# Attention scores from q and k as two scaled fp16 parts in one stack of 98 rows, with masks, scale and first norm's weights prepared beside the neighbour product

### What does this kernel compute?

```python
h = features @ neigh_W.T
h = adj @ h / (adj.sum(axis=1, keepdims=True) + 1.0)
z = concatenate([features, h], axis=-1) @ lin_W.T
...
h = rmsnorm(x, ln1_w)
q, k, v = heads(h @ wq.T), heads(h @ wk.T), heads(h @ wv.T)   # 4, 2, 2 heads of 32
q = q * cos + rotate_half(q) * sin
k = k * cos + rotate_half(k) * sin
scores = where(causal, q @ k.T / sqrt(32), -1e30)
y = softmax(scores) @ v
x = x + y @ wo.T
```

### What does the change do?

- q and k are split into two fp16 parts instead of three bf16 ones. Each head has one stack: q as high, high, low, k as high, low, high (96 rows), and two more rows for the maximum. A score tile is one matmul of 96 or 98 rows, and the mask's matmul on the diagonal. The part left out is the product of the two low parts.
- The weights of q and k are divided by a product of two powers of two, one below their own largest entry and one below that of the norm's weights; the exponential's scale, now read from a register, undoes it.
- In head splitting GpSimd keeps the addition alone, ScalarE makes one copy of 96 rows per unit and stores the values, and VectorE subtracts on 32 rows, two units behind; the buffers of q are four instead of three.
- The masks, the loads of the q and k weights and of the first norm's weights, and the scale are moved into the neighbour product; its ring keeps four places, and GpSimd reduces over the partitions there.

```diff
+MAX_UNIT = 2.0 ** 15
...
+                if u == NR:
+                    sp.dma_start(T.wqk[:, :, :, :], T.D["wqk"].rearrange("c (h r m) -> c h r m", h=NHEAD + NKV,
+                                                                         r=2)).then_inc(head_weights, 16)
+                    sp.dma_start(T.ln1_w[:, :], T.D["ln1"].broadcast_to([P, P])).then_inc(head_weights, 16)
...
+        @block.gpsimd
+        def _(pool):
+            pool.wait_ge(masks_zeroed, 3)
+            nc.gpsimd.affine_select(out=T.ident16[:, :], in_=T.ident16[:, :], compare_op=ALU.not_equal, fill=1.0,
+                                    base=0, pattern=[[-1, P]], channel_multiplier=1)
...
+            nc.gpsimd.affine_select(out=T.past_queries[:, :, :], in_=T.past_queries[:, :, :], compare_op=ALU.is_ge,
+                                    fill=-1e30, base=0, pattern=[[-P, TPG], [1, G]], channel_multiplier=-1)
+            pool.wait_ge(top_ready, 2)
+            nc.gpsimd.partition_all_reduce(top[:, 2:4], top[:, 0:2], P, RMAX).then_inc(top_of_all, 1)
...
+            def prepare(u):
+                w = T.wqk[:, :, :, :].rearrange("c h r m -> c (h r m)")
+                if u == 2:
+                    nc.vector.memset(T.ident16[:, :], 0.0).then_inc(masks_zeroed, 1)
+                if u == 3:
+                    nc.vector.memset(T.future_keys[:, :, :], 0.0).then_inc(masks_zeroed, 1)
+                if u == 4:
+                    nc.vector.memset(T.past_queries[:, :, :], 0.0).then_inc(masks_zeroed, 1)
+                if u == 10:
+                    dve.wait_ge(head_weights, 32)
+                    nc.vector.tensor_reduce(top[:, 0:1], w, AX.X, ALU.max, apply_absolute_value=True).then_inc(top_ready, 1)
+                    nc.vector.tensor_reduce(top[:, 1:2], T.ln1_w[:, :], AX.X, ALU.max,
+                                            apply_absolute_value=True).then_inc(top_ready, 1)
+                if u == 14:
+                    dve.wait_ge(top_of_all, 1)
+                    s.done(nc.vector.tensor_scalar(top[:, 2:4].bitcast(I32), top[:, 2:4].bitcast(I32), 0x7F800000, None,
+                                                   ALU.bitwise_and))
...
+                    s.mark(nc.vector.reciprocal(top[:, 1:2], top[:, 0:1]))
+                    s.done(nc.vector.tensor_tensor(T.score_unscale[:, :], top[:, 0:1], top[:, 0:1], ALU.mult))
+                    s.mark(nc.vector.tensor_scalar(T.score_unscale[:, :], T.score_unscale[:, :],
+                                                   float(1.0 / np.sqrt(np.float32(HD))), None, ALU.mult))
+                    s.done(nc.vector.tensor_scalar(w, w, top[:, 1:2], None, ALU.mult))
             for u, (g, p) in enumerate(units):
+                prepare(u)
...
-    NB = 3
+    NB = 4
...
             h = units[n][1]
-            return (T.qa[h], T.qb[h]) if h < NHEAD else (T.ka[h - NHEAD], T.kb[h - NHEAD])
+            return T.q_parts[h] if h < NHEAD else T.k_parts[h - NHEAD]
...
-        def is_query(n):
-            return units[n][1] < NHEAD
+        def low_rows(n):
+            return slice(2 * HD, 3 * HD) if units[n][1] < NHEAD else slice(HD, 2 * HD)
...
-                    dve.wait_ge(r1_ready, n - NB + 1)
-                    dve.wait_ge(first_placed, n - NB + 1)
+                    dve.wait_ge(low_ready, n - NB + 1)
                 nc.vector.tensor_tensor(q[n % NB][:, :], plain[b][:, :], cos[g % 2][:, :], ALU.mult)
                 nc.vector.tensor_tensor(rs[b][:, :], turned[b][:, :], sin[g % 2][:, :], ALU.mult).then_inc(turned_by, 1)
-                if n >= 1:
-                    remainder(n - 1)
+                if n >= 2:
+                    low(n - 2)
+            low(len(units) - 2)
+            low(len(units) - 1)
+        @block.scalar
+        def _(act):
+            def store_values(g):
+                act.wait_ge(v_ready, g + 1)
+                nc.scalar.copy(T.v[:, TPG * g:TPG * (g + 1), :, :],
+                               vp[g % 2][:, :, :].rearrange("p t (k d) -> p t k d", k=NKV)).then_inc(v_stored, 1)
+            for n, (g, h) in enumerate(units):
+                act.wait_ge(q_ready, n + 1)
+                nc.scalar.copy(stack(n)[0:3 * HD, cols(n)], q[n % NB][0:3 * HD, :]).then_inc(high_ready, 1)
                 if h == 2 and g >= 1:
                     store_values(g - 1)
-            remainder(len(units) - 1)
             store_values(NG - 1)
...
             nc.gpsimd.memset(T.v_parts[:, :, :, VW - 1:VW], 1.0).then_inc(ones_ready, 1)
-            pool.wait_ge(ones_ready, 1)
-            for n in range(len(units) + 2):
-                m = n - 2
-                if n < len(units):
-                    pool.wait_ge(turned_by, n + 1)
-                    nc.gpsimd.tensor_tensor(q[n % NB][:, :], q[n % NB][:, :], rs[n % 2][:, :], ALU.add).then_inc(q_ready, 1)
-                    pool.wait_ge(q_ready, n + 1)
-                if m >= 0:
-                    rows = hi if is_query(m) else lo
-                    pool.wait_ge(p2_ready, m + 1)
-                    pool.wait_ge(second_placed, m + 1)
-                    nc.gpsimd.tensor_tensor(stacks(m)[1][rows, cols(m)], r1[m % NB][rows, :], p2[m % NB][rows, :],
-                                            ALU.subtract).then_inc(third_placed, 1)
-                    pool.wait_ge(third_placed, m + 1)
+            for n in range(len(units)):
+                pool.wait_ge(turned_by, n + 1)
+                nc.gpsimd.tensor_tensor(q[n % NB][:, :], q[n % NB][:, :], rs[n % 2][:, :], ALU.add).then_inc(q_ready, 1)
...
-        flat = ph.ps("flat", [2, NHEAD, G], BF16)
+        flat = ph.ps("flat", [2, NHEAD, G], F16)
...
                                     keys = slice(s * G, (s + 1) * G)
-                                    nc.tensor.matmul(o, T.qa[h][:, bass.ds(q, P)], T.ka[h // 2][:, keys],
-                                                     start=True, stop=False)
-                                    last = nc.tensor.matmul(o, T.qb[h][0:2 * HD, bass.ds(q, P)],
-                                                            T.kb[h // 2][0:2 * HD, keys], start=False, stop=(s != g))
+                                    last = nc.tensor.matmul(o, T.q_parts[h][0:3 * HD, bass.ds(q, P)],
+                                                            T.k_parts[h // 2][0:3 * HD, keys], start=True, stop=(s != g))
...
                             dve.wait_ge(flat_ready, g - 1)
-                        nc.vector.tensor_copy(halves[g % 2][:, bass.ds(tile, 1), :, 0].rearrange("p a h -> p (a h)"),
-                                              neg[:, half, :]).then_inc(high_ready, 1)
+                        nc.vector.tensor_scalar(halves[g % 2][:, bass.ds(tile, 1), :, 0].rearrange("p a h -> p (a h)"),
+                                                neg[:, half, :], 1 / MAX_UNIT, None, ALU.mult).then_inc(high_ready, 1)
                         dve.wait_ge(high_ready, g * TPG + tile + 1)
-                        nc.vector.tensor_tensor(halves[g % 2][:, bass.ds(tile, 1), :, 1].rearrange("p a h -> p (a h)"),
-                                                neg[:, half, :],
-                                                halves[g % 2][:, bass.ds(tile, 1), :, 0].rearrange("p a h -> p (a h)"),
-                                                ALU.subtract).then_inc(halves_ready, 1)
+                        nc.vector.scalar_tensor_tensor(
+                            out=halves[g % 2][:, bass.ds(tile, 1), :, 1].rearrange("p a h -> p (a h)"),
+                            in0=neg[:, half, :], scalar=1 / MAX_UNIT,
+                            in1=halves[g % 2][:, bass.ds(tile, 1), :, 0].rearrange("p a h -> p (a h)"),
+                            op0=ALU.mult, op1=ALU.subtract).then_inc(halves_ready, 1)
...
-                    last = nc.scalar.copy(T.qb[h][2 * HD:2 * HD + 2, g * G:(g + 1) * G], flat[:, h, :])
+                    last = nc.scalar.copy(T.q_parts[h][3 * HD:3 * HD + 2, g * G:(g + 1) * G], flat[:, h, :])
...
-                    nc.tensor.matmul(o, T.ka[h // 2][:, keys], T.qa[h][:, qs], start=True, stop=False)
-                    last = nc.tensor.matmul(o, T.kb[h // 2][0:2 * HD + 2, keys], T.qb[h][0:2 * HD + 2, qs],
-                                            start=False, stop=not diag)
+                    last = nc.tensor.matmul(o, T.k_parts[h // 2][0:3 * HD + 2, keys], T.q_parts[h][0:3 * HD + 2, qs],
+                                            start=True, stop=not diag)
...
+            unscale = act.alloc_register("score_unscale")
+            act.reg_load(unscale, T.score_unscale[0:1, 0:1].bitcast(I32))
...
-                                               bias=shift[:, :], scale=float(1.0 / np.sqrt(np.float32(HD))))
+                                               bias=shift[:, :], scale=unscale)
...
+        def sbp(name, shape, dt=F32):
+            return prepared.enter_context(nc.sbuf_tensor(name, shape, dt))
+        T.ident16 = sbp("ident16", [P, P], F16)
+        T.past_queries = sbp("past_queries", [P, TPG, G], BF16)
```

(101 more changed lines are left out.)

### What did one profiled run look like?

The page is one execution under the profiler, slowest core; times in us unless marked ns, Lnnn a source line. Parts: engine busy times, 40 slices in busy tenths (PEclk is TensorE's granted clock), DMA queues, the critical chain, the costliest instruction groups (busy, mean ns, idle before and its releaser), DMA issues. The chain is left out here.

```text
span 7648.4 us, 200830 instructions
## 1 busy us (share of the span) xinstructions
PE 4750.7 (62%) x58839; PEld 3068.2 (40%) x58912; DVE 6177.9 (81%) x38987; ACT 3287.1 (43%) x18986; POOL 313.6 (4%) x566
## 2 busy tenths in 40 slices
PE   4555555555555555555555555554496899899799
PEld 3444444444444444444444444443343223444344
DVE  8888888888888888888888888886667687777544
ACT  4444444444444444444444444443104201677333
POOL 0000000000000000000000000000004300000111
PEclk6555555555555555555555555555698799999799
DMA  1000000000000000000000000000181000000000
GB/s 46 14 16 14 14 14 14 16 14 15 14 14 16 14 14 14 14 16 15 14 15 16 15 14 15 14 8 2 55 288 35 3 0 1 1 0 0 24 4 5
DMA packets 87612, 161.06 MB, mean 21 GB/s; under 512 B 7415, under 2 KB 17567, under 8 KB 86561
## 3 DMA queue, kind: packets, MB, share of 16 engines
q1 hardware_dynamic: 86561, 148.83, 6.2%
HBM read 146.71 MB, written 2.10 MB: 19 GB/s over the span
## 5 line engine op out<-in xcount | busy, mean ns | idle before, releaser
L441 PE MATMUL lstm_gates<-lstm_h_parts,lstm_wrec 128*128 128x1 f16 x36864 | 1790.7, 168 | 2507.0 <-DVE lstm_h_parts L600 2495.0
L441 PEld LDWEIGHTS lstm_gates<-lstm_h_parts,lstm_wrec 128*128 128x128 f16 x36864 | 1447.5, 106 | 3114.8 <-DVE lstm_h_parts L600 3094.6
L499 ACT ACTIVATE lstm_tanhs<-lstm_gates 128x3 f32<-128x3 f32 x4096 | 714.8, 175 | 2450.2 <-PE lstm_gates L441 2449.7
L441 PE MATMUL lstm_gate_o<-lstm_h_parts,lstm_wrec 128*128 128x1 f16 x12288 | 1254.7, 165 | 0.0
L623 DVE RECIPROCAL lstm_rec<-lstm_dist 128x52 f32<-128x52 f32 (+1 forms) x2560 | 1176.3, 463 | 3.0 <-issue 0.8
L590 DVE TENSOR_TENSOR_SCAN lstm_sums<-lstm_tanhs 128x3 f32<-128x3 f32 x4096 | 704.3, 172 | 532.0 <-ACT lstm_tanhs L499 443.7
L441 PEld LDWEIGHTS lstm_gate_o<-lstm_h_parts,lstm_wrec 128*128 128x128 f16 x12288 | 961.2, 104 | 0.0
L509 ACT ACTIVATE lstm_both_tanh<-lstm_sums 128x1 f32<-128x1 f32 x4096 | 639.1, 156 | 417.6 <-DVE lstm_sums L590 7.1
L464 PE MATMUL lstm_acc<-msg,lstm_wt 128*128 128x128 f32 x2048 | 780.5, 488 | 37.9 <-DVE lstm_wt L631 37.9
L595 DVE TENSOR_SCALAR lstm_guard<-lstm_sums_again 128x1 int32<-128x1 int32 x4096 | 630.0, 154 | 141.5
L504 ACT ACTIVATE lstm_tanh_o<-lstm_gate_o 128x1 f32<-128x1 f32 x4096 | 701.9, 171 | 5.2 <-issue 5.1
(11 more groups left out here) (258 smaller groups left out, 6402.1 us busy)
## 6 DMA issues: line engine op xcount, KB each, us to landing
lstm_ring<-in_adj SPq DMA_DIRECT2D x256, 256.0 KB, 2.7
gnn_ring<-in_adj SPq DMA_DIRECT2D x64, 1024.0 KB, 5.4
w<-in_w SPq DMA_DIRECT2D x2, 1364.0 KB, 8.3
heads_cos<-in_cos SPq DMA_DIRECT2D x32, 64.0 KB, 2.0
heads_sin<-in_sin SPq DMA_DIRECT2D x32, 64.0 KB, 2.0
out<-x SPq DMA_DIRECT2D x8, 256.0 KB, 2.3
w<-in_w SPq DMA_DIRECT2D x2, 512.0 KB
heads_wqk<-in_wqk SPq DMA_DIRECT2D x1, 768.0 KB, 4.2
```

The lines of the kernel that those rows point to most:

```text
L441: return nc.tensor.matmul(o, wrec[:, w, g, :], h_parts[:, (n - 1) % NH, k:k + 1], start=False, stop=True, skip_group_check=True)
L499: nc.scalar.activation(tanhs_of_gates, gates[t % 2][:, i, :], ACT.Tanh, scale=unscale).then_inc(tanhs_ready, 1)
```

### How long did it take before?

| | |
|---|---|
| time, median of 3 runs | 7651.34 us (7650.04 to 7653.22) |
| the profiled execution: its time, its span | 7650.24 us, 7648.4 us |
| busy in the span: TensorE, VectorE, ScalarE, GpSimd | 4750.7, 6177.9, 3287.1, 313.6 us |
| mean granted clock of TensorE | 0.624 |

### What happened to the run time?

New time over old: 0.9767, so faster.

The changed kernel takes 7472.8 us (median of 4 runs, 7471.67 to 7474.51) against 7650.74 us: ratio 0.9767, 95% interval 0.975 to 0.9784. That is 178 us less where 132 were forecast, inside the stated range.

What follows compares the result with a forecast made beforehand. Limits were taken as GpSimd in head splitting and TensorE in the row maxima, attention and, with transfers, the neighbour product. Savings of 20 + 9 + 6 + 55 + 45 - 3 = 132 us gave 7,519 us, range 7,455 to 7,595.

Steps and rivals of the forecast that it cites:

- Maxima: Row maxima: two score matmuls become one, VectorE's reductions then rule near 390 us where the stage takes about 450; 55 us.
- A low clock in the maxima does no harm: Row maxima: a half clock would no longer hurt, one 512-column matmul pair being shorter than one reduction; no separate size.
- Heads: Head splitting: GpSimd's subtraction goes, VectorE leads at about 2.5 us per unit; some 20 us, perhaps 9 with end and loads.
- strongest way to a slower kernel: Clock 0.50 through attention adds some 100 us; with a neighbour-product stall, about 7,680 us; slower given 0.04.
- Masks and loads: Mask stage, with TensorE idle, gives about 6 us; earlier loads share perhaps 9 us with the shorter chain at the end.
- Attention: Attention: TensorE loses a quarter of its matmuls, ScalarE and VectorE at 84% limit the 640 us stage's gain; 45 us.
- Neighbour product: Neighbour product: bound by TensorE and transfers, 0.8 MB more costs about 3 us; preparation fits VectorE's idle third.

### Why was the prediction right in its direction and range, and where its steps failed?

The change makes the kernel 178 us faster, and the largest part, 89 us, is the stage of the row maxima. Its main cause is the stack of exactly 64 rows, which the change does away with: a matmul on 64 rows between matmuls on 128 keeps TensorE from loading the next weights while it streams, so that matmuls start 0.32 us apart at full clock and not 0.215. In the kernel before, the stage took 463 us; with 66 rows instead of 64 and nothing else changed in it, 379 us; after the change, 374 us. So some 84 of the 89 us come from the 64 rows, in part by way of the clock, whose mean in the stage went from 0.88 to 0.97 with the two rows more. The range held although the reason for its largest term was wrong: the maxima gave 34 us more than forecast, the heads some 20 more and attention 8 less, so that the time fell inside it is in part luck.

- **Maxima: size and reason wrong.** I forecast 55 us, because two score matmuls become one where TensorE was busy all through and VectorE would then set the pace. VectorE does, but with each score matmul of the changed kernel issued twice the stage took 380 us against 374, so the number of matmuls alone costs 6 us at most. That holds at the granted clock of 0.97 which that run had. I had read a TensorE busy 24.53 of 25 us at half clock as one that streams. A matmul there started every 0.54 us, and every 0.32 us at full clock, where attention has one every 0.215 us at full clock: 0.1 us of each was a weight load that nothing covered. The Trainium skill (TensorEngine Tiling (Array Packing), Key Properties) states: "Changing tiling mode (not just tile) drains the TensorE". The Trainium skill (TensorEngine Tiling (Array Packing), Available Configurations) lists 64 rows as a mode apart from 128. The trace agrees with a drain at each change: 0.32 us with 64 rows, 0.215 us with 66; that these matmuls ran in such a mode is not seen in it directly. The size came of a stage of about 450 us less 390 for VectorE, taken as 55; they measured 463 and 374. For the 390 I had priced each of 256 reductions at its mean of 1.223 us; queued ones overlap, stand 1.13 us apart, and cover 295 us instead of 313.
- **A low clock in the maxima does no harm: right.** The mean granted clock fell from 0.88 to 0.61, while VectorE works 350 of 374 us. As the strongest way to a slower kernel I had named a half clock that lasts through attention; it did not come, the mean there was 0.93.
- **Heads: reason right, size wrong.** I said that without GpSimd's second operation VectorE leads and each of the 48 units takes 2.5 us, with VectorE's subtraction at the 1.119 us of the trace, and put 20 us for it and 9 more for a shorter end and earlier loads. A unit takes 2.03 us, and the heads fell from 145.9 to 99.3 us. Some 0.4 of the 1.119 us was waiting and not work: the subtraction took 0.68 us on 32 rows, 0.68 us on 96 rows with fp32 output, and 1.71 us once a second GpSimd operation was put beside it, which also took head splitting from 101 back to 155 us. Operations of GpSimd and VectorE that both read two tensors from SBUF held each other up here: in the kernel before, a subtraction that started at 5868.00 us, while GpSimd worked until 5868.64, ended at 5869.19. The Trainium skill (GPSIMD Engine Reference, Specifications) lists GpSimd's SBUF interfaces as shared with VectorE, with contention for instructions "with two SBUF inputs". The trace agrees, 0.683 against 1.710 us.
- **Masks and loads: nearly right.** The mask stage gave 7.7 us where I had 6, the earlier load of the norm's weights 3.1 us, by the wait ahead of the norm's first instruction (3.5 us before, 0.3 after). The load of the q and k weights gave nothing: head splitting starts with two memsets of VectorE (3.47 us each) that take as long.
- **Attention: right, 37 us for 45.** I had put it down to a quarter fewer matmuls on TensorE. With the score matmuls doubled there, the stage went back from 602 to 638 us (639 before), so the fewer matmuls are nearly the whole of it. ScalarE, busy 22.72 of 25 us, now stands ahead of TensorE (21.07).
- **Neighbour product: 3 us of loss forecast, none found** (234.4 us in both). GpSimd's reduction over partitions took 1.23 us there.

### What carries over to other kernels?

Compare the starts of successive matmuls with those of another stage at the same granted clock before blaming their number: a larger step with weight loads that begin only with their matmul is a lost overlap, and a padded row or two may give it back, as 66 rows for 64 did here. A duration measured beside another engine can hold time spent waiting for it, as 0.4 of 1.119 us did here; what is left when the other goes must be taken from a row where the other is idle. And a mean of queued instructions is longer than their step (1.212 against 1.13 us for the reductions).

### What did the runs show of the hardware that was not expected?

- 512-column matmuls on 128 rows that alternate with 64 rows stand 0.32 us apart at full clock, and with 66 rows 0.215 us. The weight load itself takes 0.10 us in both.
- With 64-row matmuls added to the changed kernel, the granted clock stayed at 0.50 for a stretch of 100 us in which the kernel with as many matmuls on 96 rows had 1.00, though TensorE was busy 99.11 us of it by the records (88.46 in the other).
- One VectorE subtraction of two SBUF tensors took 0.68 or 2.66 us by turns beside two GpSimd operations that follow without a gap, and GpSimd's addition 1.25 or 1.77 us. The long subtraction ended 0.55 us after the second of the two: it waited for both.
